# A two-layer graph network on one core: 100 instead of 80 of 390 edge chunks summed densely, in nine building stages, with 72-column windows

**Profile.** The page is one execution under the profiler, slowest core; times in us unless marked ns, Lnnn a source line. Parts: engine busy times, 40 slices in busy tenths (PEclk is TensorE's granted clock), DMA queues, the critical chain, the costliest instruction groups (busy, mean ns, idle before and its releaser), DMA issues.

```text
span 3235.6 us, 59003 instructions
## 1 busy us (share of the span) xinstructions
PE 2130.5 (66%) x12737; PEld 1823.3 (56%) x12738; DVE 1613.0 (50%) x5775; ACT 788.2 (24%) x2328; POOL 2390.4 (74%) x2533
## 2 busy tenths in 40 slices
PE   1477888898896666666745767677776644444444
PEld 0466677777786666666643446456654634434433
DVE  6567654466443343433436766766677333333233
ACT  3511122212221111111103544444444100000000
POOL 6777777777777777777747777777777777777776
PEclk9777667756776666656657879888898655555555
DMA  6333456644563433434322224245543422222222
GB/s 182 104 109 105 113 148 169 166 131 131 160 165 104 118 103 104 113 104 110 105 65 54 53 61 126 77 117 133 133 116 85 128 64 75 70 70 76 64 75 61
DMA packets 458587, 343.60 MB, mean 106 GB/s; under 512 B 134845, under 2 KB 415241, under 8 KB 458261
## 3 DMA queue, kind: packets, MB, share of 16 engines
q0 software_dynamic: 79616, 163.02, 19.2%
q1 hardware_dynamic: 313803, 143.57, 16.7%
q10 hardware_dynamic: 64842, 33.67, 3.6%
HBM read 314.38 MB, written 25.67 MB: 105 GB/s over the span
## 4 chain that ended last, share of the span: by engine, by line
POOL 30%; PE 29%; issue 20%; DVE 10%; DVEq 6%; DMA 3%; ACT 1%; POOLq 0%; ACTq 0%
POOL ring L602 29%; PE bank L1491 12%; PE bank L1598 7%; PE bank L1579 7%; DVEq L1375 2%; DVE work L1307 1%; DVE agg L1035 1%; DMA ring<-h_table,idx 1%; DVE SS L1027 1%; DVE work L1305 1%; DMA ring<-g_table,idx 1%; DVE win_a L1323 1%; DVE agg L1314 1%; PE bank L1523 1%; ACT agg L825 1%
## 5 line engine op out<-in xcount | busy, mean ns | idle before, releaser
L602 POOL DMA_INDIRECT ring<-g_table,idx x1244 | 1177.8, 947 | 406.8 <-issue 370.6
L602 POOL DMA_INDIRECT ring<-h_table,idx x1204 | 1143.4, 950 | 394.0 <-issue 349.4
L1491 PE MATMUL bank<-SS,ring 128*128 128x80 f32 x4976 | 988.5, 351 | 608.6 <-DMA ring<-g_table,idx 397.2
L1491 PEld LDWEIGHTS bank<-SS,ring 128*128 128x128 f32 x4976 | 938.5, 265 | 728.7 <-issue 548.4
L1035 DVE TENSOR_TENSOR agg<-agg,bank 128x80 f32 (+1 forms) x933 | 191.9, 234 | 1084.3 <-PE bank L1491 1048.8
L1579 PE MATMUL bank<-work,agg 128*128 128x490 bf16 x984 | 306.7, 438 | 189.1 <-DVE work L1305 111.3
L825 ACT ACTIVATE agg<-agg 128x128 bf16<-128x128 bf16 x984 | 314.6, 390 | 339.9 <-DVE agg L1314 280.8
L1323 DVE TENSOR_TENSOR win_a<-win_a,bank 128x490 f32 x544 | 359.5, 661 | 71.5 <-PE bank L1579 68.4
L1027 DVE TENSOR_SCALAR SS<-bank,dst_tab,w_tab 128x80 f32<-128x80 f32 x1248 | 363.8, 353 | 17.3 <-DVE work L1138 10.9
L725 ACT ACTIVATE es<-ef 128x256 f32<-128x256 f32 x390 | 160.6, 412 | 774.9 <-DVE agg L1035 715.0
L1491 PE MATMUL bank<-SS,es 128*66 128x80 f32 x2488 | 328.9, 292 | 5.3 <-ACT es L727 5.3
(11 more groups left out here) (203 smaller groups left out, 1363.7 us busy)
## 6 DMA issues: line engine op xcount, KB each, us to landing
ef<-in_edge_attr SPq DMA_DIRECT2D x390, 128.0 KB
work<-h_table SPq DMA_DIRECT2D x114, 320.0 KB
work<-g_table SPq DMA_DIRECT2D x114, 320.0 KB, 4.3
ring<-g_table,idx POOLq DMA_INDIRECT x1244
ring<-h_table,idx POOLq DMA_INDIRECT x1204
x_table<-work ACTq DMA_DIRECT2D x14, 448.0 KB, 3.3
g_table<-work ACTq DMA_DIRECT2D x14, 448.0 KB, 3.0
work<-x_table ACTq DMA_DIRECT2D x14, 448.0 KB
```

Of the source, the lines that this page charges most:

```text
L602: pool.indirect_dma_start(ring[0:rows, u, k * D:(k + 1) * D], None, table[:, :], bass.IndirectOffsetOnAxis(ap=idx[0:rows, par, u, k:k + 1] ...
L1491: last = mm(to, left, tiles[0:rows, k, :], start=(k == 0), stop=(k == K - 1))
```

**Starting point.**

| | before |
|---|---|
| time, median of 3 | 3241.82 us |
| the profiled execution, its time | 3237.48 us |
| the profiled execution, its span | 3235.6 us |
| its instructions | 59003 |
| PE busy | 2130.5 us (66%) |
| VectorE busy | 1613.0 us (50%) |
| ScalarE busy | 788.2 us (24%) |
| GpSimd busy | 2390.4 us (74%) |
| mean granted TensorE clock | 0.697 |

**Computes.**

```python
h = relu(layernorm(x))
# layer 0
m   = edge_attr_64 @ w_edge + h[src]
agg = segment_sum(m, dst) * clip(degree(dst), 1) ** -0.5
x   = x + relu(agg @ w0 + b0)
h   = relu(layernorm(x))
# layer 1: GCN with self loops, dinv = rsqrt(1 + sum of edge weights)
xw  = h @ w1
out = segment_sum(xw[src] * (dinv[src] * edge_weight * dinv[dst])[:, None], dst) + dinv**2 * xw + b1
x   = x + relu(out)
```

**Modification.**

- 100 of 390 chunks are hot (`HI` 8 to 10 iterations of 10 chunks); 29 bodies with cold chunks remain of 31.
- Bodies A: 2 instead of 4, each with 26 pairs of tiles instead of 14; a pair's one-hot spans 3 destinations per source block (294 columns) instead of 5 (490).
- Building stages: 9 instead of 6, with 34 units instead of 36; 226 tiles have 128 edges and the last 80 have 112.
- The edge features of hot chunks: 5 in each of the bodies A, B and F, instead of 8 in each of A and B.
- Cold windows have 72 columns instead of 80. Edge-feature buffers `ef`: 3 instead of 4.
- Node groups: up to two per body P. Layer 0 does the first after chunk 1 and the others after chunk 5, layer 1 all after chunk 5, instead of at most one per body at its end. The order in which a group becomes ready is taken one body earlier to match.

The core of the diff:

```diff
-    EF = 4
+    EF = 3
-    W = 80
+    W = 72
-    HI = 8
+    HI = 10
     HC = HI * U
-    UA, TA, AR = 56, 2, 52
-    NS, UB = 6, 36
+    UA, TA = 52, 2
+    NS, UB = 9, 34
+    ROWS_B = [(113, 2, P), (80, 1, 112)]
+    WA = 3
-    JA = 4
+    JA = 2
     JP = 1 + JA + 2 * NS
-    UNITS_A = [2, 1, 1, 2, 1, 1, 2, 1, 1, 2]
-    UNITS_B = [4] * 9 + [0]
+    UNITS_A = [3, 3, 2, 3, 3, 2, 3, 3, 2, 2]
+    UNITS_B = [4] * 8 + [2, 0]
-    HE = 8
+    HE = 5
...
-                link(nc.vector.tensor_scalar(order_f, iota[0:1, 0:NM], float(JP - 1), 0.0, ALU.subtract, ALU.max))
+                link(nc.vector.tensor_scalar(order_w, iota[0:1, 0:NM], float(JP - 1), 0.0, ALU.subtract, ALU.max))
+                link(nc.vector.tensor_scalar(order_f, order_w, 2.0, None, ALU.mult))
...
-                    last = nc.vector.tensor_scalar(vb[par][h], iota_h[:, 0:NW], hkeys[:, col], None, ALU.is_equal)
+                    last = nc.vector.tensor_scalar(vb[par][h][:, 0:NB * wd], iota_h[:, 0:NB * wd], hkeys[:, col], None,
+                                                   ALU.is_equal)
...
-                nc.vector.tensor_tensor(w, w, hb[par][:, 0:NW].rearrange("p (b d) -> p b d", d=WD), ALU.add
+                nc.vector.tensor_tensor(w, w, hb[par][:, 0:NB * wd].rearrange("p (b d) -> p b d", d=wd), ALU.add
...
-                        last = mm(hb[par][:, 0:NW], left[:, h, n, :], vb[par][h],
+                        last = mm(hb[par][:, 0:NB * wd], left[:, h, n, :], vb[par][h][:, 0:NB * wd],
...
# flush body on TensorE (VectorE and ScalarE do the matching parts)
                     cold(L, b, u, more)
+                    if L is L0 and b.hot_edges(u):
+                        edge_sums(b.edge + u, b.item + (b.at(u) + 1), b.es(u, 1))
                     apply(L, b.f, 2 * u)
...
# bodies P on TensorE and VectorE (ScalarE does the matching parts)
                     for u in range(U):
                         cold(L, b, u, U + 1)
-                    node_groups(pe, j, last[1], grp, node_group)
+                        if u == 1 and L is L0:
+                            first_group(pe, words[U], grp, node_group)
+                        if u == 5:
+                            other_groups(pe, words[U], 1 if L is L0 else 0, grp, node_group)
...
-                node_groups(pe, IT, words[U], grp, node_group)
+                last_groups(pe, last[1], grp, node_group)
```

More of the change, by code:

```diff
@@ L54, in gnn_two_layers @@
     EPS = 1e-5
-    HI = 8
+    HI = 10
     HC = HI * U
     NP0 = NC - HC
-    UA, TA, AR = 56, 2, 52
-    NS, UB = 6, 36
+    UA, TA = 52, 2
+    NS, UB = 9, 34
+    ROWS_B = [(113, 2, P), (80, 1, 112)]
+    BG = sum(n for _, n, _ in ROWS_B)
     UN = UA + NS * UB
[L62 to L65, removed]
+    assert sum(r * n for r, n, _ in ROWS_B) == NS * UB
+    A0 = UA * TA * P
+    assert A0 + sum(r * n * w for r, n, w in ROWS_B) == HC * CH
     RW = (TA + BG) * P
@@ L72, in gnn_two_layers @@
     WD = 5
+    WA = 3
     NW = NB * WD
     EW = 24
-    JA = 4
+    JA = 2
     JP = 1 + JA + 2 * NS
-    UNITS_A = [2, 1, 1, 2, 1, 1, 2, 1, 1, 2]
-    UNITS_B = [4] * 9 + [0]
+    UNITS_A = [3, 3, 2, 3, 3, 2, 3, 3, 2, 2]
+    UNITS_B = [4] * 8 + [2, 0]
     assert sum(UNITS_A) * JA == UA and sum(UNITS_B) == UB and JP < IT - HI
-    HE = 8
-    assert HE * (JA + NS) == HC
-    SPARE = 22
+    HE = 5
+    assert HE * (JA + 2 * NS) == HC
+    SPARE = 2
     ZEROS = sum(-(-(hi - lo) // G) for lo, hi in zip(CUTS, CUTS[1:])) + 2 * 5 + 2
-    HOT_ITEMS = U + (JA + NS) * (U + HE) + NS * U
-    assert SPARE == JP * U // 2 - (HOT_ITEMS - 1) // EF - 1
-    assert 2 * (U + HE) % EF == 0 and (2 * U + HE) % EF == 0 and JA % 2 == 0 and JP % 2 == 1
+    HOT_ITEMS = U + (JA + 2 * NS) * (U + HE)
+    for n in range(2):
+        used = sum(i % EF == n for i in range(HOT_ITEMS))
+        assert used + SPARE == JP * (U // 2) + (n == 0) and (HOT_ITEMS - 1) % EF != 1
+    assert (U + HE) % EF == 0 and U % ES == 0 and JA == 2 and JP % 2 == 1
     FS, FB, GS = 2 * U, 5, 4
     assert FS * FB >= NB > (FS - 1) * FB
+    HB = 1 + 2 * HCOL + 245 + K * EW
     x1_tab = nc.dram_tensor("x1_table", (NB * P, D), f32).ap()
@@ L124, in gnn_two_layers @@
         pick = sb("pick", [P, 2])
-        work = sb("work", [P, 4 * G * P])
+        work = sb("work", [P, HB + 2 * 2 * FB * P])
         stage = work[:, 0:2 * G * P].rearrange("p (g a n) -> p g a n", a=2, n=P)
@@ L166, in gnn_two_layers @@
         row_m = work[:, 896:908]
-        hline = work[0:1, 912:912 + 2 * RN]
-        hspan = work[0:1, 1448:1448 + RN]
+        hline = work[0:1, 912:912 + 2 * UN]
+        hspan = work[0:1, 0:UN]
         hrel = work[:, 908:909]
@@ L177, in gnn_two_layers @@
         SXr = SX[0:1, :, :].rearrange("p k n -> p (k n)")
-        hoff, hone, hones = SXr[:, 0:RN], SXr[:, 272:288], work[0:1, 3400:3400 + P]
+        hoff, hone, hones = hline[:, UN:2 * UN], SXr[:, 272:288], work[0:1, 3400:3400 + P]
         hkey, hlo = work[:, 0:HCOL], work[:, HCOL:2 * HCOL]
         hkeys = work[:, 0:1 + HCOL]
[L181 to L184, removed]
+        iota_at = 1 + 2 * HCOL
+        iota_h = work[:, iota_at:iota_at + 245].bitcast(f16)
+        sel = work[:, iota_at + 245:HB].rearrange("p (k n) -> p k n", k=K)
+        gs = work[:, HB:HB + GS * FB * P].rearrange("p (s b d) -> p s b d", s=GS, d=P)
+        VB = HB + 2 * FB * P
+        vb = [[work[:, VB + (2 * a + h) * 245:VB + (2 * a + h + 1) * 245].bitcast(bf16) for h in range(2)]
               for a in range(2)]
-        lw0 = work[:, 3284:3540].bitcast(bf16).rearrange("p (a h n) -> p a h n", a=2, h=2)
-        assert 2 * HCOL + 1 <= 657 and 902 + K * EW <= 1024 and 1024 + 2 * FB * P <= 2304
+        lw0 = work[:, VB + 980:VB + 1236].bitcast(bf16).rearrange("p (a h n) -> p a h n", a=2, h=2)
+        assert RW <= 896 and 2 * (1 + BG) <= 12 and 912 + 2 * UN <= 1792 and 1792 + RW <= 2688 and UN <= 400
         lw1 = agg[:, 1, 0:12 * P // 2].bitcast(bf16).rearrange("p (a h w n) -> p a h w n", a=2, h=2, w=3)
         hw = [agg[:, 1, 768 + n * HCOL:768 + (n + 1) * HCOL] for n in range(3)]
-        row_w = agg[:, 1, 1760:1760 + RW]
-        hwb = agg[:, 1, 2624:2624 + HCOL // 2].bitcast(bf16)
-        hoh = agg[:, 1, 2800:2800 + 2 * P].bitcast(bf16).rearrange("p (a h n) -> p a h n", a=2, h=2)
+        row_w = agg[:, 1, 2048:2048 + RW]
+        hwb = agg[:, 1, 2688:2688 + HCOL // 2].bitcast(bf16)
+        hoh = agg[:, 1, 2900:2900 + 2 * P].bitcast(bf16).rearrange("p (a h n) -> p a h n", a=2, h=2)
+        assert 768 + 3 * HCOL <= 2048 and 2688 + HCOL // 2 <= 2900
         hbuf = agg[:, 0, 0:NB * P].rearrange("p (b d) -> p b d", d=D)
@@ L358, in __init__ @@
                 self.units = {"A": UNITS_A, "B": UNITS_B}.get(kind, [0] * U)
-                self.tiles = 2 if kind == "A" else 1
-                self.mixed = kind in "AB"
+                self.tiles, self.wd = (2, WA) if kind == "A" else (1, WD)
+                self.mixed = kind in "ABF"
                 self.slots = 2 if kind == "P" else EF
@@ L365, in at, with es @@
                 return min(2 * u, u + HE) if self.mixed else u
+            def es(self, u, hot=0):
+                return (u + hot) % ES
             def hot_edges(self, u):
@@ L374, in place, with body_a @@
                 return slot, n + SPARE if slot < 2 and self.kind != "P" else n
+        HU2 = U + HE
         def body_0():
             return Body("0", 0, 0)
[L379 to L383, removed]
+        def body_a(k):
+            return Body("A", k + 1, k * HU2 + U, U % EF, k * (HU2 // EF) + U // EF, k * HE, k * sum(UNITS_A))
@@ L392, in body_f @@
-            return Body("F", f * 2 + (JA + 2), f * (2 * U + HE) + base, base % EF,
-                        f * ((2 * U + HE) // EF) + base // EF, f=f)
+            base = U + (JA + 1) * HU2
+            return Body("F", f * 2 + (JA + 2), f * (2 * HU2) + base, base % EF, f * (2 * HU2 // EF) + base // EF,
+                        f * (2 * HE) + (JA + 1) * HE, f=f)
         def body_p(j):
-            return Body("P", j, j * U + HC, 0, j * (U // 2))
-        assert body_f(NS - 1).j == JP - 1 and body_p(JP).item == body_f(NS - 1).item + U == HOT_ITEMS
@@ L400, in node_groups, with first_group @@
-        def node_groups(eng, i, count, grp, work):
-            if isinstance(i, int) and i == 0:
-                return
+            return Body("P", j, j * U + HC, 1, j * (U // 2))
+        assert body_f(NS - 1).j == JP - 1 and body_p(JP).item == body_f(NS - 1).item + HU2 == HOT_ITEMS
+        def first_group(eng, count, grp, work):
             n = eng.snap(count, min_val=0, max_val=NG)
             with eng.If(n > 0):
-                with eng.Fori(0, n):
+                work()
+                eng.reg_add(grp, grp, 1)
+            with eng.Else():
+                pass
@@ L407, in node_groups, with other_groups @@
+        def other_groups(eng, count, done, grp, work):
+            n = eng.snap(count, min_val=0, max_val=NG)
+            with eng.If(n > done):
```

(153 more changed lines are left out.)

78 lines of the change are left out of this document (38 added, 40 removed).

**Forecast.** GpSimd's gather issue was taken to bound both layers: 3242 us less 200 us for 160 gathers is 3042, plus 30 us coming back (about 14 pairs, 10 and 2 A bodies, 4 node groups) gives 3072 us, range 3040 to 3115.

**After the run.** Change in run time: +3.2%.

The changed kernel takes 3343.62 us, the median of 4 runs (3341.57 to 3349.58), against 3242.1 us for the kernel before (four runs): ratio 1.0319, 95% interval 1.0303 to 1.0335. It is 102 us slower, where 3072 us was forecast. The profiled execution has a span of 3339.7 us and 63185 instructions; TensorE is busy 69% of it, GpSimd 67%. The chain of work that ended last is now 41% TensorE and 10% GpSimd, where it was 29% and 30%.

The account below looks back on a forecast made before the run.

Parts of the forecast that it names:

- The saving: Both layers: 20 chunks of four gathers leave each, 160 gathers at 1.25 us, 200 us, all on the path.
- a pair carries about the same work as before: Layer 0's pairs: three more run at the PE-bound rate, 240 gathers at 0.06 us more, about 14 us.
- The other charges: Time coming back besides layer 0's pairs: A bodies 10 us in layer 1, 2 us in layer 0; node groups 4 us.
- Node groups: Layer 0's first five bodies P: two groups per body exceed PE's free time, 65 us in 200; 4 us charged.
- the ring: Ten slots absorb part of layer 1's A-body excess, 10 us charged, and most of the doubled node groups, 4 us charged.
- The start and the A bodies: A bodies: 10 us in layer 1, for 50 to 61 us of ScalarE weighting against 50 us gathering; 2 us in layer 0.
- The way to slower that was named: A unit's span or stage's 118 columns exceeded: hot chunks run cold, 320 more gathers per layer, 800 us, 4040 us; 4%.
- the profile's mechanisms of loss: Whole kernel: losses seen in the profile were claimed not to reach 200 us together; chance of slower 0.04.
- the sum had 30: Whole kernel: the charges coming back, 30 us, added to 3042 us to give 3072 us.

**Why the prediction was wrong.**

The forecast was 3072 us, faster by 170 us; the kernel became 102 us slower.

**The saving was right.** 160 gathers of 1.25 us leave GpSimd's list, 200 us. Layer 1 shows it: from its first gather to the end it took 1570.9 us before and 1498.1 us after, 73 us less of the 100 us that are its share.

**The step that failed: "a pair carries about the same work as before", so layer 0's pairs keep their rate.** The forecast kept 1.31 us per gather there, 105 us per pair of bodies B and F; the pairs took 126 us. The work was indeed about the same (TensorE's busy time in a pair rose only from 93 to 98 us). What changed was what SyncE has to wait for ahead of the table blocks, which no busy time shows. The change put hot chunks' edge features into the flush bodies, and SyncE issues them in front of the table blocks; with three edge-feature buffers instead of four, the load waits for a conversion that waits for TensorE's latest edge sums, so each of about four pairs of blocks per flush body was issued when TensorE already wanted it. TensorE waited 149 us for them in layer 0, 0.8 us for any block before. This is the main cause of the outcome. With the table blocks issued ahead of the edge features on SyncE, and all else as changed, the wait is 15 us and the kernel takes 3165.1 us: the order of issue costs 173 to 179 us and turns a gain of 2.1% into a loss of 3.2%. Those 3165.1 us are still 93 us above the forecast and outside its range of 3040 to 3115; what fills these 93 us is told below. In the kernel before, blocks held back in the same bodies cost 82 us with no work added.

The code said so. SyncE's list for a flush body is, in both kernels (its index loads left out),

```python
for u in range(U):
    if u < U - 2:
        items(b, u + 2, u + 3)       # edge features; in the changed kernel two loads for the first five chunks
    block_load(L0, hg, f, u)         # two table blocks
```

and the forecast read what the bodies compute, not what SyncE waits for between two loads. A load that waits holds back the later loads of its engine: in one flush body two blocks go out at 976.43 us, 0.86 us after the conversion for the next chunk ended (975.57 us), and are used at 980.54 us. The Trainium skill, in "DMA: Bandwidth & Descriptors", section "Anatomy of one DMA — SWDGE (gpsimd) path", says that any semaphore wait of a DMA happens on the issuing sequencer before dispatch; the trace agrees for loads that SyncE issues.

**The other charges were too small.** The spans before and after, stage by stage, against a rate of 50 us per body:

| stage | bodies, before to after | us before | us after | us more than the bodies account for | the same, blocks issued first |
|---|---|---|---|---|---|
| layer 0, start to first flush | 7 to 5 | 433.3 | 393.2 | 60 | 37 |
| layer 0, later pairs | 10 to 16 | 525.5 | 1011.0 | 186 | 26 |
| layer 0, bodies P to the last node group | 14 to 8 | 685.3 | 418.6 | 33 | 34 |
| layer 1, first gather to first flush | 7 to 5 | 360.6 | 287.7 | 27 | |
| layer 1, the rest | 24 to 24 | 1210.3 | 1210.4 | 0 | |

The table's sum is 306 us; less the 200 us of gathers it is 106 us, and the two spans differ by 104 us (the change of layers took 2 us less). The last column is the kernel in which blocks go first; its layer 0 is only 3.5 us shorter than before although it gathers 80 times less.

- Node groups: 4 us were charged, because the ring was to cover two in a body; 33 us were lost. Two groups stretch a body P to 58 us, and five such bodies come in a row, 40 us over the rate; the three behind them take 41 us each and give part back. The ring did not cover it: GpSimd waited 53 us for ring slots in this stage, 6 us before.
- The start and the A bodies: 12 us were charged for both layers, 64 us were lost (37 in layer 0 without the late blocks, 27 in layer 1). In layer 0 the first gather from `h_table` starts 9 us later (106.0 to 115.1 us) and the first unit 12 us later (151.0 to 162.6 us). From there the two bodies A take 55 us each at a granted clock of 0.56, where four took 46 us each at 0.75, by these windows of the kernel before and the changed one (the clock is the third number from the end); whether the low clock made them longer or the waits in them kept the clock low is not shown.

```profile
151.00:334.00 183.00, 138.98 (x1009) 120.60 (x1009) 130.52 (x463) 33.71 (x144) 138.83 (x145) 0.75 0.39 106
```

```profile
162.60:272.40 109.80, 87.89 (x504) 76.69 (x504) 80.02 (x339) 14.37 (x60) 74.93 (x80) 0.56 0.31 85
```

- In layer 1 the two bodies A take 60 us each, where four took 48. The forecast had 50 to 61 us of weighting by ScalarE for such a body and let the ring absorb part of the excess over 50; the body came out at the upper end, with TensorE waiting in turn for ScalarE's weightings (32 us) and VectorE (21 us) in the two.
- "About the same work in a pair" is fair for the work itself: with the blocks issued first a pair takes 106 us, and the forecast had 105.

**The way to slower that was named** (the data overrun a unit's span, all hot chunks run cold, 4040 us) did not happen. The sentence that the profile's mechanisms of loss don't together reach 200 us was wrong: against the rate of 50 us per body they reach 306 us, of which the sum had 30, and the largest was not on the list.

**What to carry to other kernels.**

When a change puts loads into a body, read the issuing engine's list line by line: what does each load wait for, and which prefetch stands behind it? Issue what the bounding engine needs next ahead of a load whose buffer this same engine has to free; else the prefetch closes into a loop and each landing is waited for in full. Busy time doesn't show this, the distance from a load's issue to its use does: 11 us for the first two blocks of a flush body in the kernel before (699.70 to 710.75 us), 3.7 us in the changed one (964.96 to 968.63 us).

**What the runs showed of the hardware.**

Here a wait cost TensorE more than its length. Behind a wait of 5 us the 20 instructions of one pair of blocks took 4.6 us; in the kernel before and in the changed kernel with the table blocks issued ahead of the edge features, once the clock had risen in the flush body, they took 2.43 to 2.49 us, about half, as the two clock levels of 1.2 and 2.4 GHz would have it. Just before that wait the changed kernel's TensorE ran at the higher level: its eight edge sums took 0.61 us at 974.42 us, and 1.10 us where the body began at the lower one. The windows of a flush body, of the kernel before, the changed one and the one with blocks first (the granted clock is the third number from the end):

```profile
705.10:747.60 42.50, 41.81 (x372) 41.52 (x372) 8.37 (x33) 15.42 (x30) 28.67 (x31) 0.91 0.77 216
```

```profile
957.20:1025.20 68.00, 50.62 (x412) 49.98 (x412) 10.08 (x44) 18.10 (x40) 39.62 (x43) 0.76 0.62 166
```

```profile
746.70:793.10 46.40, 45.12 (x412) 44.67 (x411) 9.84 (x42) 17.78 (x40) 35.13 (x38) 0.89 0.89 236
```

The granted clock falls from 0.91 to 0.76 with the waits and returns to 0.89 without them; the same 412 instructions are busy for 50.6 and 45.1 us. In one pair of bodies B and F of the changed kernel, 126.2 us for 105.9 before, 16.7 us are the waits for blocks, and `apply`'s own busy time rose from 24.9 to 30.3 us; the shorter body B took a little of this back. The Trainium skill, in "TensorE: Matmul & The Clock Gate", section "HAM oscillation — how this bites in real kernels", describes this pattern, a DMA wait in every step after which the next step starts at the low clock; these rows agree.
